# Decoder kernel on eight cores: context-attention scores with the keys as fixed operand in both halves of the array

**Profiler page.** How to read it: one execution, slowest core, us unless ns; L and a number is a source line. 1 busy time by engine, 2 the same in 40 slices (tenths; PEclk the granted TensorE clock), 3 DMA queues, 4 the chain that set the end, 5 groups by cost and what they waited for, 6 DMA issues and landing times.

```text
span 232.6 us, 4149 instructions; the slowest of 8 cores (231.0 to 232.6 us)
## 1 busy us (share of the span) xinstructions
PE 219.7 (94%) x1357; PEld 174.0 (75%) x1357; DVE 146.8 (63%) x471; ACT 132.7 (57%) x430; POOL 97.3 (42%) x71
## 2 busy tenths in 40 slices
PE   7799989999999998999999999989999999999992
PEld 4578879899999665888864765567756766989981
DVE  1267858767757784475994587479996578632212
ACT  3456444554664546799683589433376686875130
POOL 1035655845744591313311355049142000599800
PEclk9999999999999999999999999999999999999998
DMA  5999999795242427959104030049970099920000
GB/s 159 227 308 325 189 261 328 246 121 182 93 132 78 154 90 239 282 151 298 75 3 151 30 90 3 0 162 277 315 268 1 0 290 288 352 89 3 0 0 23
DMA packets 10965, 36.52 MB, mean 157 GB/s; under 512 B 2112, under 2 KB 3264, under 8 KB 9792
## 3 DMA queue, kind: packets, MB, share of 16 engines
q1 hardware_dynamic: 10944, 36.26, 52.3%
HBM read 36.13 MB, written 0.13 MB: 156 GB/s over the span
## 4 chain that ended last, share of the span: by engine, by line
PE 57%; POOL 14%; DVE 12%; issue 7%; ACT 5%; DMA 3%; SPq 1%; POOLq 0%; DVEq 0%; ACTq 0%
POOL rounded L2071 9%; PE bank L467 7%; PE bank L860 5%; PE banks4to L524 3%; PE bank L476 3%; DMA ring<-in_sa_wv 3%; PE banks4to L880 2%; PE banks4to L513 2%; PE banks4to L493 2%; POOL area_a L1652 2%; PE banks4to L502 2%; PE bank L897 2%; POOL area_a L1864 2%; PE banks4to L1503 2%; PE bank L1237 2%
## 5 line engine op out<-in xcount | busy, mean ns | idle before, releaser
L202 POOL TENSOR_TENSOR rounded<-ring,rounded 128x1024 fp32r<-128x1024 f32 (+1 forms) x18 | 42.1, 2340 | 42.1 <-DVE rounded L184 29.7
L467 PE MATMUL bank<-xs,rounded 128*128 128x256 f32 x168 | 24.2, 295 | 0.7 <-POOL rounded L202 0.7
L340 POOL TENSOR_TENSOR rstd<-vareps,minus_half 128x1 f32<-128x1 f32 x8 | 4.4, 552 | 44.6 <-DVE vareps L318 24.9
L467 PEld LDWEIGHTS bank<-xs,rounded 128*128 128x128 f32 x168 | 21.7, 191 | 1.6 <-POOL rounded L202 1.1
L597 ACT ACTIVATE area_a<-area_a 128x128 f32<-128x128 f32 (+1 forms) x32 | 14.3, 448 | 10.8 <-DVE area_a L646 10.6
L2071 POOL TENSOR_TENSOR rounded<-area_a,rounded 128x768 fp32r<-128x768 f32 x10 | 18.0, 1832 | 0.0
L2227 DVE SCALAR_TENSOR_TENSOR area_c<-banks4to,area_c 128x96 f32<-128x96 f32 x32 | 7.9, 311 | 15.0 <-PE banks4to L2125 14.0
L1108 POOL TENSOR_TENSOR area_b<-area_b,minus_half 128x4 f32<-128x4 f32 x8 | 8.1, 1009 | 21.7 <-DVE area_b L1045 21.7
L524 PE MATMUL banks4to<-rounded 128*128 128x256 f32 x96 | 14.6, 288 | 1.1 <-DVE rounded L666 0.6
L604 ACT ACTIVATE area_a<-banks4to 128x384 f32<-128x384 f32 x16 | 7.8, 488 | 13.2 <-PE banks4to L502 13.1
L524 PEld LDWEIGHTS banks4to<-rounded 128*128 128x128 f32 x96 | 12.9, 190 | 2.3 <-POOL rounded L202 0.8
(11 more groups left out here) (300 smaller groups left out, 572.0 us busy)
## 6 DMA issues: line engine op xcount, KB each, us to landing
area_a<-in_ex_w SPq DMA_DIRECT2D x5, 1152.0 KB, 14.8
ring<-in_sa_qk SPq DMA_DIRECT2D x7, 512.0 KB, 13.0
ring<-in_fa_wqo SPq DMA_DIRECT2D x7, 512.0 KB, 6.8
area_b<-in_ex_w SPq DMA_DIRECT2D x3, 1152.0 KB, 13.9
ring<-in_sa_wo SPq DMA_DIRECT2D x4, 512.0 KB, 12.7
ring<-in_ca_wq SPq DMA_DIRECT2D x4, 512.0 KB, 5.8
ring<-in_ca_wo SPq DMA_DIRECT2D x4, 512.0 KB, 3.7
ring<-in_sa_wv SPq DMA_DIRECT2D x3, 512.0 KB, 11.8
```

What stands on the lines that cost most here:

```text
L202: pool.tensor_tensor(self.slots[s][:, 1, part], self.ring.weights(name, index, SLOT)[:, part], self.slots[s][:, 0, part], ALU.subtract).th ...
L467: last = pe.matmul(dst, w[:, k, s, r, c, :], xs[:, m, c, :], start=first, stop=end)
```

**Old kernel.**

| what | value |
| --- | --- |
| time, two runs | 234.33 and 252.68 us (median 243.51) |
| the profiled execution, its own time | 234.76 us |
| its span on the slowest core (core 1) | 232.6 us |
| spans of all cores | 231.0 to 232.6 us |
| granted TensorE clock by core | 0.996 to 1.0 |
| PE busy (TensorE) | 219.7 us, 94% |
| DVE busy (VectorE) | 146.8 us, 63% |
| ACT busy (ScalarE) | 132.7 us, 57% |
| POOL busy (GpSimd) | 97.3 us, 42% |
| chain that ended last, share of PE | 57% |

**Task.**

```python
q = (x @ Wq + bq).reshape(b, s, 16, 128).transpose(0, 2, 1, 3)
k = (ctx @ Wk + bk).reshape(b, 64, 4, 128).transpose(0, 2, 1, 3)
v = (ctx @ Wv + bv).reshape(b, 64, 4, 128).transpose(0, 2, 1, 3)
k, v = jnp.repeat(k, 4, axis=1), jnp.repeat(v, 4, axis=1)
q, k = _rmsnorm(q, qn_w), _rmsnorm(k, kn_w)
scores = jnp.einsum('bhsd,bhed->bhse', q, k) / np.sqrt(128) + mask
probs = jax.nn.softmax(scores, axis=-1)
out = jnp.einsum('bhse,bhed->bhsd', probs, v).transpose(0, 2, 1, 3).reshape(b, s, 2048) @ Wo
x = _layernorm(x + out)
```

**Patch.** For each unit there were four products, each with one head's turned queries (128x128) as the fixed operand and the keys (128 columns, 64 of them zeros) moving; scores came out with tokens on the partitions. Now the 64 keys are the fixed operand, and the turned queries of two heads (256 columns) move. The even heads go to one half of the array's columns and the odd heads to the other. The result, keys on the partitions, is copied by VectorE out of PSUM (128x256) and turned back by two transposes on TensorE. Some semaphores are merged, and the memset of the zero columns goes.

```diff
-    kT = a.cut(KV, P)
+    kT = a.cut(KV, KEYS)
...
-        dve.memset(kT[:, :, KEYS:P], 0.0)
...
-        def scores(i):
+        def cross(i):
             pe.wait_ge(qT_ready, i + 1)
             if i == 0:
                 pe.wait_ge(kT_ready, 1)
-            elif i < UNITS - 1:
+            else:
+                pe.wait_ge(crossed_kept, i)
+            for odd in range(2):
+                last = pe.matmul(crossbank[odd * KEYS:(odd + 1) * KEYS, 0:2 * P], kT[:, i % QUADS, :],
+                                 qT[i % 2][:, odd:QUAD:2, :], start=True, stop=True)
+            last.then_inc(crossed, 1)
+
+        def turn_scores(i):
+            pe.wait_ge(crossed_kept, i + 1)
+            if 0 < i < UNITS - 1:
                 pe.wait_ge(scaled, i)
-            for j in range(QUAD):
-                last = pe.matmul(score(i)[:, tile_cols(j)], qT[i % 2][:, j, :], kT[:, i % QUADS, :],
-                                 start=True, stop=True)
+            for j in range(QUAD // 2):
+                last = pe.transpose(score(i)[:, tile_cols(j)], scoresT[i % 2][:, j, :], st.ident[:])
             last.then_inc(scored, 1)
...
         for i in range(UNITS - 2):
             turn_q(i)
             project(i + 2)
-            scores(i)
+            cross(i)
             if i == 1:
                 fold_values(pe, 3)
...
             if i >= 2:
                 project_out(i - 2)
+            turn_scores(i)
             if 0 < i < UNITS - 3:
                 turn_probs(i - 1)
         turn_q(UNITS - 1)
-        scores(UNITS - 2)
+        cross(UNITS - 2)
         turn_probs(UNITS - 4)
-        scores(UNITS - 1)
+        turn_scores(UNITS - 2)
+        cross(UNITS - 1)
         project_out(UNITS - 4)
+        turn_scores(UNITS - 1)
         turn_probs(UNITS - 3)
...
+        def keep_cross(i):
+            dve.wait_ge(crossed, i + 1)
+            if i >= 2:
+                dve.wait_ge(scored, i - 1)
+            dve.tensor_copy(scoresT[i % 2][:, :, :], crossbank[:, 0:2 * P].rearrange("p (j n) -> p j n", j=2)
+                            ).then_inc(crossed_kept, 1)
...
         for i in range(UNITS - 3):
             keep_q(i + 1)
+            keep_cross(i)
             if i:
                 normalise(i - 1)
             scale_scores(i)
...
         keep_q(UNITS - 1)
+        keep_cross(UNITS - 3)
+        normalise(UNITS - 4)
         scale_scores(UNITS - 3)
-        normalise(UNITS - 4)
+        keep_cross(UNITS - 2)
         squares(UNITS - 1)
         mean_squares(UNITS - 1)
         scale_scores(UNITS - 2)
+        keep_cross(UNITS - 1)
         normalise(UNITS - 3)
         scale_scores(UNITS - 1)
         normalise(UNITS - 2)
```

More of the change, by code:

```diff
@@ L729, in context_attention @@
     kbank, vbank, VALUES = kvbank[0:KEYS, :], kvbank[KEYS:P, :], slice(KEYS, P)
-    vwbank = b[2:4]
+    vwbank, crossbank = b[2:4], b[6]
     UNITS = QUADS * TILES
@@ L750, in context_attention @@
     negmax, rowsum, rinv = ([a.cut(QUAD) for _ in range(2)] for _ in range(3))
+    cross_at = [AREA_C - (2 - i) * 2 * P for i in range(2)]
+    scoresT = [st.area_c.whole[:, at:at + 2 * P].rearrange("p (j n) -> p j n", j=2) for at in cross_at]
     ctxT, bk, bv, bq, norms, amask = st.ctxT, st.ca_bk, st.ca_bv, st.ca_bq, st.ca_norms, st.ca_amask
[L753 to L757, removed]
+    kv_projected, k_biased_then_mean, k_squared = (sem(f"ca_{x}") for x in (
+        "kv_projected", "k_biased_then_mean", "k_squared"))
+    k_rms, k_normed, v_kept = (sem(f"ca_{x}") for x in ("k_rms", "k_normed", "v_kept"))
+    v_then_k_turned, kT_ready, vT_ready = (sem(f"ca_{x}") for x in ("v_then_k_turned", "kT_ready", "vT_ready"))
+    crossed, crossed_kept = sem("ca_crossed"), sem("ca_crossed_kept")
     vw_done, vw_ready = sem("ca_vw_done"), sem("ca_vw_ready")
@@ L795, in bias_context_keys @@
         dve.wait_ge(kv_projected, 1)
-        dve.tensor_tensor(k[0:KEYS, :], kbank, bk[0:KEYS, :], ALU.add).then_inc(k_biased, 1)
+        dve.tensor_tensor(k[0:KEYS, :], kbank, bk[0:KEYS, :], ALU.add).then_inc(k_biased_then_mean, 1)
     def square_context_keys(act):
-        act.wait_ge(k_biased, 1)
+        act.wait_ge(k_biased_then_mean, 1)
         for g in range(KV):
@@ L806, in average_context_keys @@
         dve.wait_ge(k_squared, 1)
-        dve.tensor_scalar(kms[0:KEYS, :], kss[0:KEYS, :], 1.0 / HD, RMS_EPS, ALU.mult, ALU.add).then_inc(k_mean, 1)
+        dve.tensor_scalar(kms[0:KEYS, :], kss[0:KEYS, :], 1.0 / HD, RMS_EPS, ALU.mult, ALU.add).then_inc(k_biased_then_mean, 1)
     def normalise_context_keys(act):
@@ L816, in root_context_keys @@
     def root_context_keys(pool):
-        pool.wait_ge(k_mean, 1)
+        pool.wait_ge(k_biased_then_mean, 2)
         pool.tensor_tensor(krms[0:KEYS, :], kms[0:KEYS, :], st.minus_half[0:KEYS, 0:KV], ALU.pow).then_inc(k_rms, 1)
@@ L846, in keep_context_values @@
         act.activation(v[VALUES, :], vbank, ACT.Copy).then_inc(v_kept, 1)
-    st.turn_context_values = lambda pe: turn_keys(pe, v, VALUES, vturn, v_kept, v_turned)
+    st.turn_context_values = lambda pe: turn_keys(pe, v, VALUES, vturn, v_kept, v_then_k_turned)
     st.keep_context_values = keep_context_values
@@ L905, in tensor @@
         fold_values(pe, 2)
-        pe.wait_ge(k_biased, 1)
+        pe.wait_ge(k_biased_then_mean, 1)
         pe.wait_ge(st.xs_lo, 2)
         project(0, lambda: before.tensor_turn(pe, 1))
-        turn_keys(pe, k, slice(0, KEYS), kturn, k_normed, k_turned)
+        turn_keys(pe, k, slice(0, KEYS), kturn, k_normed, v_then_k_turned)
         project(1)
@@ L955, in keep_qT @@
             if i >= 2:
-                act.wait_ge(scored, i - 1)
+                act.wait_ge(crossed, i - 1)
             act.activation(qT[i % 2][:, :, :], turnbank[:, :].rearrange("p (h n) -> p h n", h=QUAD),
@@ L979, in scalar @@
         act.wait_ge(st.ca_loaded, 16 * 5)
-        act.wait_ge(v_turned, 1)
+        act.wait_ge(v_then_k_turned, 1)
         for g in range(KV):
@@ L998, in scalar @@
         act.wait_ge(consts_ready, 1)
-        act.wait_ge(k_turned, 1)
-        act.activation(kT[:, :, 0:KEYS], kturn[:, 0:KV * KEYS].rearrange("p (g k) -> p g k", g=KV), ACT.Copy,
+        act.wait_ge(v_then_k_turned, 2)
+        act.activation(kT[:, :, :], kturn[:, 0:KV * KEYS].rearrange("p (g k) -> p g k", g=KV), ACT.Copy,
                        scale=gain).then_inc(kT_ready, 1)
@@ L1053, in scale_scores @@
             for j in range(QUAD):
-                last = dve.scalar_tensor_tensor(cells[s][:, j, :], score(i)[:, j * P:j * P + KEYS],
+                last = dve.scalar_tensor_tensor(cells[s][:, j, :], score(i)[:, j * KEYS:(j + 1) * KEYS],
                                                 qrms[s][:, j:j + 1], amask[:, i // QUADS, :], ALU.mult, ALU.add)
```

**After the run.** The edit cost 0.71% of the run time.

The kernel after takes 236.67 us against 234.97 us before (medians of all 29 and 28 runs). The ratio is 1.0071, with a 95% interval of 1.0051 to 1.0091, so the change costs 1.2 to 2.1 us, 1.7 us at the middle.

What follows compares the result with a forecast made beforehand. The prediction took TensorE to bound the steady part and VectorE to be nearly full in the last three units. It set 0.5 us gained against 0.5 and 1.3 lost, took 0.9 slower as likeliest: 234.5 to 235.4 us, range 233.6 to 237.0.

Steps and rivals of the forecast that it cites:

- The halves overlap: Scores of a steady unit on TensorE: two products in halves plus two transposes take 0.74 to 0.89 us instead of 0.89.
- Six steady units gain 0.5 us: Steady part of the stage: the gain of 0 to 0.15 us per unit comes to about 0.5 us over six units.
- the copy costs nothing: Steady part: VectorE's 0.34 us copy falls into its 1.30 us wait for exponentials; 0.87 us of output products hides it from TensorE.
- Unit 0 waits 0.5 us: First unit of the stage: no filler work hides the copy, so TensorE waits about 0.5 us.
- Three copies push the end back by 1.0 us, and waits add 0.3: Last three units: VectorE, busy 3.83 of 4.00 us, delays the last softmax about 1.0 us; scores, copy, turn order adds 0.3.
- Of the 1.3 us I take 0.9: Whole kernel: the summed loss of about 1.3 us is cut to a likeliest 0.9, as some TensorE waits were already open.
- The other side, 233.3 us with everything absorbed: Halves overlap fully, projection pieces absorb the tail's waits, and 0.15 us in each of 8 units remains; no separate chance given.

**Why the prediction was wrong.**

The kernel was forecast to become 0.9 us slower (235.4 from 234.5 us). It became slower by 0.71%, 1.7 us on 234.97, with an interval of 1.2 to 2.1 us. The direction was right, and the size was about half of what came.

The main cause of the slowdown is VectorE's work at the end of the stage, which runs through eight units, 0 to 7. In the last three units VectorE has next to no waits (0.07 us in all up to the normalising of unit 5, the sixth of the eight units), and the change puts three copies of 128x256, 0.33 us each, into its row ahead of that normalising, on which all of TensorE's remaining row hangs. Of the 2.29 us by which the end of the stage came later in the traces, they are 0.99. When ScalarE made these three copies in stretches where it waited, the end of the stage came 1.01 us earlier with the same work on TensorE, and again 0.97 us earlier where unit 0 had its old scores. Next in size are TensorE's wait in unit 0 (0.66 us, from the kernel with that unit's old scores) and the later return of the scores in unit 4 (0.48 us). The last is read from the traces: with the new scores in the first five units only, the end of the stage came 1.22 us later, though unit 5 began only 0.83 us later. No run turned the scores back ahead of the output products.

Point by point:

- **"The halves overlap, so a unit gains 0 to 0.15 us."** Wrong in sign. The price of the pair of products in halves was scaled down from four products of the same form, which took 1.01 us. The pair takes 0.58 us, inside the 0.50 to 0.65 forecast, but the next full-width product then takes 0.19 us more (the output products went from 0.87 to 1.06 us). With 0.22 us for turning back, a unit takes 3.91 to 3.92 us instead of 3.83. The Trainium skill, "TensorEngine Tiling (Array Packing)", section "Key Properties", says that changing the tiling mode drains TensorE, while changing the tile within a mode does not. The traces agree with this. In unit 1 the value folds, four products that are also in halves, follow the pair, and there they take 0.86 us instead of the 1.01 of before, while the full-width turning behind them takes 0.37 instead of 0.22. The chain of waits of the kernel after:

```profile
99.01 0.86 PE bank L841 x8
99.87 0.37 PE banks4to L890 x2
```

  The kernel before had the sign of it, one row behind the four products that the price was taken from: the two transposes there took 0.37 us where elsewhere they took 0.24. Four products paid for one change of form, and so do two. The chain before:

```profile
99.72 0.37 PE banks4to L889 x2
...
120.89 1.06 PE bank L897 x4
```

  The last line is output products between projection pieces with 64 fixed columns: 1.06 us there too, instead of 0.87.
- **"Six steady units gain 0.5 us."** Up to unit 5's turning, units 1 to 4 lost 0.18 us: unit 1 gave 0.11 back, thanks to the folds behind its pair, and units 2 to 4 lost about 0.10 each. This step alone is off by 0.7 us.
- **"In the steady part the copy costs nothing, as VectorE waits 1.30 us there and the output products hide it."** Right for the throughput of both engines. It missed the delay of the result: the scores come back behind the output products, so VectorE's scaling starts 0.48 us later after the turning (3.89 instead of 3.41 us). That is free while VectorE has waits left, and is paid once, in unit 4, behind which it has next to none.
- **"Unit 0 waits 0.5 us."** Right in mechanism: TensorE's idle time was 0.53 us, and the unit became 0.66 us longer, with its dearer products.
- **"Three copies push the end back by 1.0 us, and waits add 0.3."** The copies were right: the three moved to ScalarE were worth 1.01 us. The extra waits between unit 4's scaling and unit 5's normalising were 0.07 us (9.04 against 7.97 us, less the copies). What the forecast had as waits here arose one step earlier, in the 0.48 us of the point above.
- **"Of the 1.3 us I take 0.9, since some waits of TensorE there were already open."** This was a discount without a row, and it failed. The last softmax did have such room; unit 5's normalising, which sets the end, had none. In the kernel before that product ended at 119.38 us and TensorE turned its result from 119.44 on. With three idle copies added to the kernel before, two stood ahead of that product and counted (0.65 us in the trace), and the third stood behind it and did not. The change put all three ahead of it. Without the discount the sum was 1.3 us, within the interval of what was measured; of the 1.0 us from there to the traces' 2.3, 0.7 are the steady part, where a gain of 0.5 us was counted and 0.18 was lost, and the rest is unit 0 and the waits, each about 0.15 us more than counted.
- **The other side, 233.3 us with everything absorbed,** did not come: with the turning back, a unit's scores cost TensorE 0.99 us instead of 0.89, and behind the last output products of the stage the two kernels have the same 108.8 us, so nothing was absorbed.

The sum of the terms in the traces is 2.3 us, more than the 1.7 us of the timed ratio. The timed interval ends at 2.1. The median span of the slowest core was also 2.1 to 2.3 us longer (234.6 us, against 232.3 and 232.5 in two groups of runs of the kernel before), so the stage's loss is real. What lies outside the span shrank: 1.8 us at the median instead of 2.2. It was 1.8 to 1.9 us in all five kernels built on the changed file and 2.0 us in the one built on the file before. Why is not known; no run here was made for it.

**What to carry to other kernels.**

Before pricing a copy by an engine's idle time, find for each part of the stage the first operation that the rest hangs on, and count what is put ahead of it in the busy engine's row. Here VectorE's idle time took the copies of the first five units (though TensorE waited 0.53 us for the first of them), and the three at the end counted in full, 0.33 us each.

A detour over another engine costs more than its busy time. Where a filler hides it, the result still comes later, and where there is none (the first unit) the wait stands open. Products in halves of the array are worth more in long groups than in pairs between full-width ones, as each group pays for its change of form: here a pair gave back 0.10 us of 0.87, and a group of four products 0.60 us of twice 0.87.

An engine that waits in the same stretch, here ScalarE, is the first place for new work, rather than the one without waits. That alone did not make the change pay: with the three copies on ScalarE the kernel still took 1.1 us more than before.

**What the runs showed of the hardware.**

- Four records of products with 64 fixed and 256 moving fp32 columns, in alternating halves, took 0.58 us and made the full-width products around them 0.19 us longer, 0.77 us in all. Four records at full width with the same 256 columns took 0.87 us. So the two halves gave back only 0.10 us of work that looks half as long, while eight such records in the kernel before took 1.01 us and made the transposes behind them 0.13 us longer (0.37 instead of 0.24 us), 1.14 in all against twice 0.87.
- The weight load of the pair shows the same thing from another side. This is the answer for the pair's line in the kernel after, minimum, median and maximum of each operation in ns, and then what its engine waited for:

```profile
L881 PEld LDWEIGHTS banks4to<-area_b,area_a x32: 132/134/137, 95.0 to 118.9; 128*64 128x64 f32 x32
L881 PE MATMUL banks4to<-area_b,area_a x32: 379/404/431, 95.0 to 119.2; 128*64 128x256 f32 x32
its engine sat idle before it (us, times) until:
  issue: 2.5, 8
```

  Ahead of the eight pairs there are 2.5 us without a load and without a releaser in the records: 0.36 us ahead of each of the first six, which follow a projection, and 0.17 ahead of the last two. Behind a pair, where nothing else holds it, the next full-width load comes after another 0.39 us. The four products of before had no such gap. Whether all of it is the change of mode was not tried.
- ScalarE's copy of 128x256 fp32 out of PSUM took 0.36 to 0.39 us by its record and VectorE's 0.41 to 0.42. ScalarE had the room for three of them in its waits.
- The Trainium skill, "TensorEngine Tiling (Array Packing)", section "PSUM Bottleneck", advises using both ScalarE and VectorE to empty PSUM when tiling makes TensorE faster. Here the reason was another, a busy row on VectorE rather than a faster TensorE, but the remedy held: 1.01 us at the end of the stage.
